# Gated cross-attention and FFN block: the query and key weights turned and copied one by one, float32 projections in halves by context columns

## The chip, the cores and the metric

One core of one Trainium2 chip. The metric is the device time of one execution in microseconds. A core has five engines with in-order instruction streams: TensorE (PE) for matrix products and transposes, VectorE (DVE), ScalarE (ACT), GpSimd (POOL) and SyncE (SP), which here issues most of the DMAs. They wait for each other by semaphores.

## The reference

Shapes: x is 4 x 512 x 512, the context 4 x 512 x 256, Wq and Wk 128 x 256, the FFN weight 512 x 512, all float32.

```python
query = einsum('bnc,dc->bnd', ctx, Wq) + bq
key = einsum('bnc,dc->bnd', ctx, Wk) + bk
attention = softmax(einsum('bnd,bmd->bnm', query, key), axis=-1)
x = x + tanh(g_xattn) * einsum('bln,bmn->blm', layernorm(x), attention)
out = einsum('bln,nk->blk', layernorm(x), weight) * scale
out = out * tanh(norm(out)) / (norm(out) + eps)
x = x + tanh(g_ffn) * out * minimum(0.99 / norm(out), 1)
```

## The kernel before

Four batches b = 0 to 3, each in four tiles of 128 rows. Per batch the context (512 x 256) is turned by PE into two tiles of 128 context columns (`turn_ctx`, L1073, j = 0 and 1), projected to query and key (`project`, L1084, i = 0 is the query, 1 the key), multiplied to four energy tiles (`energy`, L1103), and put through a softmax (row maximum on DVE, exponential on ACT). The probabilities and the normalized x are each split into two float16 parts, turned by transposing DMAs on SP's queue, and multiplied (`attend`). The sum with x is normalized, split, turned and multiplied with the FFN weight (`ffn`). A product of split parts takes three matmuls (L1065 to L1067).

Batches 0 and 1 are special in the front (`FULL = 2`): context, weights, query and key stay whole in float32 (`ct_full`, `wqk_full`, `qk_full`), and `project` does one float32 matmul for each of the two tiles of context columns (L1097).

Every engine's order is written out by hand, one call after another, and no engine goes past an instruction whose wait is not met. What bears on the change:

- ACT issues the DMAs of Wq and Wk (L557, L558) into the two halves of `wqk_rows`, then four small ones, then loads its table. Both weight DMAs count on one semaphore.
- PE begins with ten products of a zero tile (`keep_busy`, called fillers here, L1071), turns the two context tiles of batch 0, then all four 128-column pieces of Wq and Wk (`turn_weights_qk`, L1168) into one PSUM bank, does two more fillers, the projections of batch 0, turns context 1 and does the energies of batch 0. Turning context 2 and the projections of batch 1 follow.
- ACT copies the first turned context tile (`copy_ct`, L464), then all 512 columns of the turned weights (`copy_wqk`, L545), rounds them (`wqk_hi`, L549), splits x (L509) and copies the query with its bias (`copy_q`, L469).
- DVE, among the statistics of x, copies the second turned context tile (`copy_ct2`, L728), does x_parts (L759) and `wqk_lo` (L859), and then copies the key with its bias (`copy_k`, L734).
- SP issues context 0, the four x tiles of batch 0, contexts 1 and 2 and the FFN weight, in this order, before anything else.

`project` waits once, ahead of its first product, for both context tiles and for the weights:

```python
if b < FULL and i == 0:
    pe.wait_ge(ct_full_done, b + 1)
    pe.wait_ge(ct2_full_done, b + 1)
    pe.wait_ge(wqk_full_done, 1)
```

Of the kernel before, what the change touches and what calls it, by code (L numbers as in the profile page):

```python
# [11 lines left out]
ACT = mybir.ActivationFunctionType  # L12
# [14 lines left out]
def gated_block(nc, x, ctx, g_xattn, g_ffn, wq, bq, wk, bk, w, scale, out):  # L27
    P = 128
    B, S, N = x.shape
    C = ctx.shape[2]  # L30
    D = wq.shape[0]
    T = S // P
    CT = C // P
    assert (B, T, CT, D, N, S) == (4, 4, 2, P, T * P, T * P)
    LAST = B - 1
    FULL = 2

    with ExitStack() as stack:
# [9 lines left out]
        def sems(names):  # L48
            return [sem(n) for n in names.split()]
# [3 lines left out]
        wqk_rows = sbuf("wqk_rows", [P, 2 * C])  # L53
# [5 lines left out]
        ident = sbuf("ident", [P, P])  # L59
# [3 lines left out]
        wqk_full = sbuf("wqk_full", [P, 2 * C])  # L63
# [42 lines left out]
        def qk_bank(b, i):  # L106
            return (ffn_ps[0], ffn_ps[2])[i] if b in (1, 2) else (front_ps[2], front_ps[0])[i]
# [19 lines left out]

        w_turn_bank = ffn_ps[0]
        w_max_bank = ffn_ps[2]

        wqk_in, bias_in, gates_in, w_in, scale_in = sems("wqk_in bias_in gates_in w_in scale_in")
        ctx_in = [sem(f"ctx_in{b}") for b in range(B)]
# [315 lines left out]
        def _(act):  # L448
# [13 lines left out]
            def copy_ct(b, j):  # L462
                act.wait_ge(turned, CT * b + 1)
                act.activation(ct_full[:, b % 2, j, :], turn_bank(b, j)[:, :], ACT.Copy).then_inc(ct_full_done, 1)  # L464
# [23 lines left out]
            def sum_x(b, l):  # L488
                n = T * (b - 1) + l
                act.wait_ge(x_in[b][l], 16)  # L490
                if n == 0:
                    act.wait_ge(w_turned, 1)
                if n > 0:
                    act.wait_ge(x_sum_done, n)
                act.activation(x_junk[:, 0, :], x_rows[:, b, l, :], ACT.Copy, accum_out=x_sum[:, b, l:l + 1]).then_inc(x_sum_done, 1)
# [46 lines left out]

            def copy_wqk():
                act.wait_ge(w_turned, 1)
                act.activation(wqk_full[:, :], w_turn_bank[:, :], ACT.Copy).then_inc(wqk_full_done, 1)  # L545

            def weights_qk_hi():
                act.wait_ge(wqk_full_done, 1)
                act.activation(wqk_hi[:, :], wqk_full[:, :], ACT.Copy).then_inc(wqk_hi_done, 1)  # L549
# [6 lines left out]

            act.dma_start(wqk_rows[:, 0:C], wq).then_inc(wqk_in, 16)  # L557
            act.dma_start(wqk_rows[:, C:2 * C], wk).then_inc(wqk_in, 16)  # L558
            act.dma_start(b_q[:, :], bq.rearrange("(d a) -> d a", a=1)).then_inc(bias_in, 16)
            act.dma_start(b_k[:, :], bk.rearrange("(d a) -> d a", a=1)).then_inc(bias_in, 16)  # L560
            act.dma_start(gates[:, 0:1], g_xattn.rearrange("(a n) -> a n", a=1).to_broadcast([P, 1])).then_inc(gates_in, 16)
            act.dma_start(gates[:, 1:2], g_ffn.rearrange("(a n) -> a n", a=1).to_broadcast([P, 1])).then_inc(gates_in, 16)
            act.preload_act_table(ACT.Exp)
            copy_ct(0, 0)
            copy_wqk()
            weights_qk_hi()
            x_hi(0, 0)
# [495 lines left out]
        def _(pe):  # L1063
# [5 lines left out]
            def keep_busy(n, bank):  # L1069
                for i in range(n):  # L1070
                    pe.matmul(bank[:, :], warm[:, 0:P], warm[:, :], start=i == 0, stop=i == n - 1)  # L1071
# [12 lines left out]
            def project(b, i):  # L1084
                if b < FULL and i == 0:
                    pe.wait_ge(ct_full_done, b + 1)
                    pe.wait_ge(ct2_full_done, b + 1)
                    pe.wait_ge(wqk_full_done, 1)
                if b >= FULL and i == 0:
                    pe.wait_ge(ct_lo_done, CT * (b - FULL + 1))  # L1090
                    pe.wait_ge(wqk_lo_done, 1)
                if b == 2:
                    pe.wait_ge((q_full_done, k_full_done)[i], 2)
                for j in range(CT):
                    c = slice((i * CT + j) * P, (i * CT + j + 1) * P)
                    if b < FULL:
                        last = pe.matmul(qk_bank(b, i)[:, :], wqk_full[:, c], ct_full[:, b % 2, j, :], start=j == 0, stop=j == CT - 1)  # L1097
                        continue
                    last = split_product(qk_bank(b, i)[:, :], wqk_hi[:, c], wqk_lo[:, c], ct_hi[:, j, :], ct_lo[:, j, :],
                                         j == 0, j == CT - 1)  # L1100
                last.then_inc(qk_done, 1)

            def energy(b, m):  # L1103
# [60 lines left out]

            def turn_weights_qk():
                pe.wait_ge(wqk_in, 32)
                for i in range(T):
                    last = pe.transpose(w_turn_bank[:, i * P:(i + 1) * P], wqk_rows[:, i * P:(i + 1) * P], ident[:, :])  # L1168
                last.then_inc(w_turned, 1)
# [6 lines left out]
            pe.wait_ge(warm_done, 1)  # L1176
            keep_busy(10, pv_ps[0])
            pe.wait_ge(ident_done, 2)
            turn_ctx(0, 0)
            turn_ctx(0, 1)  # L1180
            turn_weights_qk()
            keep_busy(2, pv_ps[0])
            project(0, 0)
            project(0, 1)
            turn_ctx(1, 0)
# [5 lines left out]
            turn_ctx(2, 0)  # L1191
            project(1, 0)
            project(1, 1)
            turn_ctx(2, 1)
# [76 lines left out]
```

## Time and profile before

| what | value |
|---|---|
| three runs | 130.24, 130.76, 132.56 us; median 130.76 |
| the profiled execution | 130.24 us, its span 128.2 us |
| PE busy | 118.5 us, 92% of the span |
| DVE busy | 103.3 us, 81% |
| ACT busy | 82.5 us, 64% |
| POOL busy | 79.4 us, 62% |

The span runs from the first to the last instruction of the trace. Busy shares are averages over the whole span; the front, where PE, DVE, ACT and DMAs wait for one another, and the rest, which PE fills, have to be read apart.

### The profile page before, as it was taken

The numbers are of one execution on the slowest core, as the hardware profiler recorded it, in microseconds if no ns is written. First come the engines' busy times: TensorE is split into PE (matmuls) and PEld (weight loads), VectorE is DVE, ScalarE is ACT, GpSimd is POOL, SyncE is SP. The second block draws the span as 40 slices with busy tenths as digits, with TensorE's granted clock in tenths as the row PEclk, the third lists the DMA queues.
The fourth block names the chain that finished last, engine by engine and source line by source line (L and its number), as shares of the span: only waits on it lengthen the run. The fifth ranks groups of instructions, "written<-read, shape, count | busy, mean of one in ns | idle before, by whom it ended". The sixth has DMA issues, their size and how long they took to land.

```text
span 128.2 us, 1986 instructions
## 1 busy us (share of the span) xinstructions
PE 118.5 (92%) x517; PEld 57.9 (45%) x517; DVE 103.3 (81%) x241; ACT 82.5 (64%) x206; POOL 79.4 (62%) x149
## 2 busy tenths in 40 slices
PE   6989998999999889999999999999999999999920
PEld 2444453564644445745544444444444444445400
DVE  0069889999999967997999799779999487491962
ACT  0453799899999958969968959917444323423330
POOL 2056879562059762689899789988876566215110
PEclk9999999999999999999999999999999999999995
DMA  2989999799999985898898969998996845772062
GB/s 55 337 235 376 337 229 228 155 211 167 278 229 208 242 245 88 124 199 167 152 212 213 236 151 196 130 240 203 278 175 202 154 92 128 151 215 84 16 229 82
DMA packets 58042, 24.51 MB, mean 191 GB/s; under 512 B 50864, under 2 KB 53424, under 8 KB 58032
## 3 DMA queue, kind: packets, MB, share of 16 engines
q1 hardware_dynamic: 57024, 23.99, 83.8%
q10 hardware_dynamic: 1008, 0.40, 1.4%
q8 instruction: 4, 0.07, 0.2%
q14 instruction: 6, 0.05, 0.1%
HBM read 7.87 MB, written 4.19 MB: 94 GB/s over the span
## 4 chain that ended last, share of the span: by engine, by line
PE 58%; DVE 14%; DMA 4%; ACT 4%; SPq 3%; issue 2%; POOL 1%; POOLq 0%; DVEq 0%
PE ffn_ps L1065 10%; PE ffn_ps L1067 10%; PE ffn_ps L1066 10%; PE pv_ps L1065 8%; PE pv_ps L1066 7%; PE pv_ps L1067 7%; DVE p_parts L746 5%; DMA xt<-x_parts 4%; SPq L181 3%; DVE neg_max L738 2%; DVE w_max L830 2%; ACT probs L475 2%; PE front_ps L1067 1%; PE front_ps L1065 1%; PE front_ps L1066 1%
## 5 line engine op out<-in xcount | busy, mean ns | idle before, releaser
L1065 PE MATMUL pv_ps<-pt,xt 128*128 128x512 f16 x64 | 24.3, 379 | 1.3 <-DMA pt<-p_parts 0.7
L1066 PE MATMUL pv_ps<-pt,xt 128*128 128x512 f16 x64 | 24.3, 379 | 0.0
L1067 PE MATMUL pv_ps<-pt,xt 128*128 128x512 f16 x64 | 24.3, 379 | 0.0
L1065 PE MATMUL ffn_ps<-w_hi,zt 128*128 128x512 f16 x60 | 22.8, 379 | 0.0
L1066 PE MATMUL ffn_ps<-w_hi,zt 128*128 128x512 f16 x60 | 22.7, 379 | 0.0
L1067 PE MATMUL ffn_ps<-w_lo,zt 128*128 128x512 f16 x60 | 22.7, 379 | 0.0
L527 ACT ACTIVATE wqk_full<-ffn_ps,f_unit 128x512 bf16<-128x512 f32 x15 | 10.2, 681 | 11.8 <-PE ffn_ps L1067 11.8
L520 ACT ACTIVATE z_parts<-zn 128x512 f16<-128x512 f32 x15 | 9.4, 626 | 12.9 <-POOL zn L342 12.9
L318 POOL TENSOR_SCALAR xn<-x_rows,x_nm,x_rstd 128x512 f32<-128x512 f32 x16 | 13.8, 861 | 4.6 <-DVE x_parts L759 3.9
L342 POOL TENSOR_SCALAR zn<-y_rows,y_nm,y_rstd 128x512 f32<-128x512 f32 x16 | 15.3, 954 | 1.7 <-issue 1.5
L785 DVE TENSOR_TENSOR z_parts<-zn,z_parts 128x512 f16<-128x512 f32 x15 | 11.1, 748 | 3.5 <-ACT z_parts L520 3.3
L746 DVE SCALAR_TENSOR_TENSOR p_parts<-probs,p_factor,p_parts 128x512 f16<-128x512 f32 x16 | 13.2, 822 | 0.5 <-ACT p_parts L486 0.5
L509 ACT ACTIVATE x_parts<-xn 128x512 f16<-128x512 f32 x16 | 9.8, 619 | 3.9 <-POOL xn L318 3.9
L348 POOL TENSOR_TENSOR norm<-sq_sum,half 128x2 f32<-128x2 f32 (+1 forms) x9 | 6.4, 713 | 9.2 <-ACT wqk_full L527 9.2
L759 DVE TENSOR_TENSOR x_parts<-xn,x_parts 128x512 f16<-128x512 f32 x16 | 11.5, 716 | 0.5 <-ACT x_parts L509 0.5
L768 DVE SCALAR_TENSOR_TENSOR y_rows<-pv_ps,y_gate,x_rows 128x512 f32<-128x512 f32 x16 | 11.7, 738 | 0.0
L486 ACT ACTIVATE p_parts<-probs,p_factor 128x512 f16<-128x512 f32 x16 | 11.4, 716 | 0.1
L818 DVE SCALAR_TENSOR_TENSOR y_rows<-ffn_ps,f_all,y_rows 128x512 f32<-128x512 f32 x15 | 10.9, 741 | 0.0
L773 DVE BATCH_NORM_STATS2 y_bn<-y_rows 128x6 f32<-128x512 f32 x16 | 10.9, 681 | 0.0
L1065 PEld LDWEIGHTS pv_ps<-pt,xt 128*128 128x128 f16 x64 | 6.2, 98 | 10.1 <-issue 2.3
L307 POOL TENSOR_TENSOR x_rstd<-x_ve,minus_half 128x1 f32<-128x1 f32 x16 | 10.1, 634 | 1.0
L475 ACT ACTIVATE probs<-front_ps,neg_max 128x512 f32<-128x512 f32 x14 | 9.5, 678 | 1.6 <-DVE neg_max L738 1.4
(130 smaller groups left out, 233.6 us busy)
## 6 DMA issues: line engine op xcount, KB each, us to landing
x_rows<-in_x SPq DMA_DIRECT2D x16, 256.0 KB, 4.8
out<-y_rows SPq DMA_DIRECT2D x15, 256.0 KB, 2.3
ctx_rows<-in_ctx SPq DMA_DIRECT2D x4, 512.0 KB, 6.7
ws_rows<-in_L_ffn_weight SPq DMA_DIRECT2D x1, 1024.0 KB, 11.5
scale_all<-in_L_ffn_scale SPq DMA_DIRECT2D x1, 256.0 KB, 11.6
xt<-x_parts SPq DMA_TRANSPOSE x16, 3.7
pt<-p_parts SPq DMA_TRANSPOSE x16, 3.2
zt<-z_parts SPq DMA_TRANSPOSE x15, 3.2
```

What stands on the lines that cost most here:

```text
L318: pool.tensor_scalar(xn[:, l % 2, :], x_rows[:, b, l, :], x_nm[:, b, l:l + 1], x_rstd[:, b, l:l + 1], ALU.add, ALU.mult).then_inc(xn_done, 1)
L342: pool.tensor_scalar(zn[:, l % 2, :], y_rows[b % 2][:, l, :], y_nm[:, b, l:l + 1], y_rstd[:, b, l:l + 1], ALU.add, ALU.mult).then_inc(zn_d ...
L475: act.activation(probs[:, m, :], energy_bank(b, m)[:, :], ACT.Exp, bias=neg_max[:, b, m:m + 1], accum_out=exp_sum[:, b, m:m + 1]).then_inc ...
L486: act.activation(p_parts[:, m, 0, :], probs[:, m, :], ACT.Copy, scale=p_factor[:, b, m:m + 1]).then_inc(p_hi_done, 1)
L746: dve.scalar_tensor_tensor(out=p_parts[:, m, 1, :], in0=probs[:, m, :], scalar=p_factor[:, b, m:m + 1], in1=p_parts[:, m, 0, :], op0=ALU.m ...
L759: dve.tensor_tensor(x_parts[:, l, 1, :], xn[:, l % 2, :], x_parts[:, l, 0, :], ALU.subtract).then_inc(x_lo_done, 1)
L768: dve.scalar_tensor_tensor(out=y_rows[b % 2][:, l, :], in0=pv_ps[n % 2][:, :], scalar=y_gate[:, 0:1], in1=x_rows[:, b, l, :], op0=ALU.mult ...
L773: dve.bn_stats(y_bn[:, b, l, :], y_rows[b % 2][:, l, :]).then_inc(y_bn_done, 1)
L785: dve.tensor_tensor(z_parts[:, l, 1, :], zn[:, l % 2, :], z_parts[:, l, 0, :], ALU.subtract).then_inc(z_lo_done, 1)
L1065: pe.matmul(dst, lhs_hi, rhs_hi, start=start, stop=False)
L1066: pe.matmul(dst, lhs_lo, rhs_hi, start=False, stop=False)
L1067: return pe.matmul(dst, lhs_hi, rhs_lo, start=False, stop=stop)
```

## The change

Wq and Wk get a semaphore each. PE turns Wq before the context and Wk after it, two transposes each, into a PSUM bank each. The opening fillers are seven ahead of Wq and three behind it; the two fillers ahead of the projections are gone. ACT copies 256 columns of the turned weights at a time, the part of Wq ahead of the first context copy. `project` keeps only the split products of batches 2 and 3; for batches 0 and 1 `project_half(b, i, j)` does one float32 product, for one tile of context columns, with its own waits for that weight and that context tile. A wait on `w_turned` in `sum_x` and one on `wqk_full_done` in `weights_qk_hi` count to two.

```diff
-        w_turn_bank = ffn_ps[0]
+        w_turn_bank = ffn_ps[0], ffn_ps[2]
...
                 if n == 0:
-                    act.wait_ge(w_turned, 1)
+                    act.wait_ge(w_turned, 2)
...
-            def copy_wqk():
-                act.wait_ge(w_turned, 1)
-                act.activation(wqk_full[:, :], w_turn_bank[:, :], ACT.Copy).then_inc(wqk_full_done, 1)
+            def copy_wqk(i):
+                c = slice(i * C, (i + 1) * C)
+                act.wait_ge(w_turned, i + 1)
+                act.activation(wqk_full[:, c], w_turn_bank[i][:, c], ACT.Copy).then_inc(wqk_full_done, 1)
 
             def weights_qk_hi():
-                act.wait_ge(wqk_full_done, 1)
+                act.wait_ge(wqk_full_done, 2)
...
-            act.dma_start(wqk_rows[:, 0:C], wq).then_inc(wqk_in, 16)
-            act.dma_start(wqk_rows[:, C:2 * C], wk).then_inc(wqk_in, 16)
+            act.dma_start(wqk_rows[:, 0:C], wq).then_inc(wq_in, 16)
+            act.dma_start(wqk_rows[:, C:2 * C], wk).then_inc(wk_in, 16)
...
+            copy_wqk(0)
             copy_ct(0, 0)
-            copy_wqk()
+            copy_wqk(1)
             weights_qk_hi()
...
             def project(b, i):
-                if b < FULL and i == 0:
-                    pe.wait_ge(ct_full_done, b + 1)
-                    pe.wait_ge(ct2_full_done, b + 1)
-                    pe.wait_ge(wqk_full_done, 1)
...
-                    if b < FULL:
-                        last = pe.matmul(qk_bank(b, i)[:, :], wqk_full[:, c], ct_full[:, b % 2, j, :], start=j == 0, stop=j == CT - 1)
-                        continue
...
+            def project_half(b, i, j):
+                pe.wait_ge(wqk_full_done, i + 1)
+                pe.wait_ge((ct_full_done, ct2_full_done)[j], b + 1)
+                c = slice((i * CT + j) * P, (i * CT + j + 1) * P)
+                product = pe.matmul(qk_bank(b, i)[:, :], wqk_full[:, c], ct_full[:, b % 2, j, :], start=j == 0, stop=j == CT - 1)
+                if j == CT - 1:
+                    product.then_inc(qk_done, 1)
...
-            def turn_weights_qk():
-                pe.wait_ge(wqk_in, 32)
-                for i in range(T):
-                    last = pe.transpose(w_turn_bank[:, i * P:(i + 1) * P], wqk_rows[:, i * P:(i + 1) * P], ident[:, :])
+            def turn_weights_qk(i):
+                pe.wait_ge((wq_in, wk_in)[i], 16)
+                for j in range(i * CT, (i + 1) * CT):
+                    last = pe.transpose(w_turn_bank[i][:, j * P:(j + 1) * P], wqk_rows[:, j * P:(j + 1) * P], ident[:, :])
                 last.then_inc(w_turned, 1)
...
-            keep_busy(10, pv_ps[0])
+            keep_busy(7, pv_ps[0])
             pe.wait_ge(ident_done, 2)
+            turn_weights_qk(0)
+            keep_busy(3, pv_ps[0])
             turn_ctx(0, 0)
             turn_ctx(0, 1)
-            turn_weights_qk()
-            keep_busy(2, pv_ps[0])
-            project(0, 0)
-            project(0, 1)
+            turn_weights_qk(1)
+            project_half(0, 0, 0)
+            project_half(0, 0, 1)
+            project_half(0, 1, 0)
+            project_half(0, 1, 1)
...
-            project(1, 0)
-            project(1, 1)
+            project_half(1, 0, 0)
+            project_half(1, 0, 1)
+            project_half(1, 1, 0)
+            project_half(1, 1, 1)
```

The order of PE from its start to the energies of batch 0, before (`warm` is the zero tile of the fillers, `ident` the identity of the transposes, `front_ps`, `pv_ps` and `ffn_ps` PSUM banks):

```order
L1071 MATMUL pv_ps0<-warm 128x512 x9
L1081 MATMUL front_ps0<-ident,ctx_rows 128x128 [waits ctx_in0,ident_done]
L1081 MATMUL front_ps0<-ident,ctx_rows 128x128 x3
L1081 MATMUL front_ps1<-ident,ctx_rows 128x128 x4
L1168 MATMUL ffn_ps0<-ident,wqk_rows 128x128 [waits wqk_in]
L1168 MATMUL ffn_ps0<-ident,wqk_rows 128x128 x3
L1071 MATMUL pv_ps0<-warm 128x512 x2
L1097 MATMUL front_ps2<-ct_full,wqk_full 128x512 [waits wqk_full_done,ct2_full_done,ct_full_done]
L1097 MATMUL front_ps2<-ct_full,wqk_full 128x512
L1097 MATMUL front_ps0<-ct_full,wqk_full 128x512 x2
L1081 MATMUL pv_ps0<-ident,ctx_rows 128x128 [waits ctx_in1]
```

The same place now:

```order
L1073 MATMUL pv_ps0<-warm 128x512 x6
L1172 MATMUL ffn_ps0<-ident,wqk_rows 128x128 [waits wq_in,ident_done]
L1172 MATMUL ffn_ps0<-ident,wqk_rows 128x128
L1073 MATMUL pv_ps0<-warm 128x512 x3
L1083 MATMUL front_ps0<-ident,ctx_rows 128x128 [waits ctx_in0]
...
L1172 MATMUL ffn_ps2<-ident,wqk_rows 128x128 [waits wk_in]
L1172 MATMUL ffn_ps2<-ident,wqk_rows 128x128
L1103 MATMUL front_ps2<-ct_full,wqk_full 128x512 [waits ct_full_done,wqk_full_done]
L1103 MATMUL front_ps2<-ct_full,wqk_full 128x512 [waits ct2_full_done,wqk_full_done]
L1103 MATMUL front_ps0<-ct_full,wqk_full 128x512 [waits ct_full_done,wqk_full_done]
L1103 MATMUL front_ps0<-ct_full,wqk_full 128x512 [waits ct2_full_done,wqk_full_done]
```

Two of the four weight transposes stand ahead of the context's, in the middle of the fillers, and each of the four float32 products has waits of its own. The row left out is the other seven transposes of the context, as before.

The order of ACT from its table load to the query copy, before:

```order
L563 ACT_TABLE_LOAD
L464 ACTIVATE ct_full<-front_ps0 128x512 [waits turned]
L545 ACTIVATE wqk_full<-ffn_ps0 128x512 [waits w_turned]
L549 ACTIVATE wqk_hi<-wqk_full 128x512 [waits wqk_full_done]
L509 ACTIVATE x_parts<-xn 128x512 [waits xn_done]
L469 ACTIVATE qk_full<-front_ps2,b_q 128x512 [waits bias_in,qk_done]
```

and now:

```order
L564 ACT_TABLE_LOAD
L546 ACTIVATE wqk_full<-ffn_ps0 128x256 [waits w_turned]
L464 ACTIVATE ct_full<-front_ps0 128x512 [waits turned]
L546 ACTIVATE wqk_full<-ffn_ps2 128x256 [waits w_turned]
L550 ACTIVATE wqk_hi<-wqk_full 128x512 [waits wqk_full_done]
L509 ACTIVATE x_parts<-xn 128x512 [waits xn_done]
L469 ACTIVATE qk_full<-front_ps2,b_q 128x512 [waits bias_in,qk_done]
```

One copy of 512 columns became two of 256, one of them ahead of the context copy. The orders of DVE, POOL and SP are as before.

## Rows read from the trace of the kernel before

**Rows 1.** Chain of waits, 0 to 47 us: start, length (us), what.
```profile
36.17 1.01 SPq L181
...
40.67 5.29 DMA xt<-x_parts
...
46.01 0.39 PE pv_ps L1065
```

**Rows 2.** Stretch, length; busy PE, weight loads, DVE, ACT, POOL; PE clock granted, DMA, GB/s.
```profile
10.00:12.00 2.00, 1.80 (x5) 0.49 (x3) 1.99 (x6) 0.81 (x2) 1.30 (x4) 1.00 1.09 376
...
20.00:36.00 16.00, 15.41 (x63) 8.57 (x62) 15.97 (x27) 15.45 (x41) 7.29 (x12) 1.00 1.03 208
...
60.00:116.00 56.00, 56.00 (x260) 25.98 (x259) 47.88 (x119) 32.20 (x82) 41.99 (x76) 1.00 0.88 182
```

**Rows 3.** Instructions in order of time, 0 to 9 us: start, length, which.
```profile
0.73 0.42 ACTq L557 DMA_DIRECT2D wqk_rows<-in_L_xattn_Wq  x1
...
1.17 4.45 PE L1071 MATMUL pv_ps<-warm 128*128 128x512 bf16 x10 [1.17 <-DVE warm L861]
...
5.66 1.07 PE L1081 MATMUL front_ps<-ident,ctx_rows 128*128 128x128 f32 x8
6.33 0.60 ACT L464 ACTIVATE ct_full<-front_ps 128x512 f32<-128x512 f32 x1 [1.08 <-PE front_ps L1081]
...
6.57 0.60 PE L1168 MATMUL ffn_ps<-ident,wqk_rows 128*128 128x128 f32 x4
...
7.00 0.59 PE L1071 MATMUL pv_ps<-warm 128*128 128x512 bf16 x2
...
7.37 0.66 DVE L728 COPY ct_full<-front_ps 128x512 f32<-128x512 f32 x1
...
8.13 3.67 PE L1097 MATMUL front_ps<-ct_full,wqk_full 128*128 128x512 f32 x8 [0.53 <-DVE ct_full L728]
```

**Rows 4.** The same view, 9 to 14 us.
```profile
9.58 0.69 DVE L751 BATCH_NORM_STATS2 x_bn<-x_rows 128x6 f32<-128x512 f32 x1 [0.95 <-DMA x_rows<-in_x]
9.58 0.63 ACT L509 ACTIVATE x_parts<-xn 128x512 f16<-128x512 f32 x1 [1.12 <-POOL xn L318]
...
10.12 0.69 ACT L469 ACTIVATE qk_full<-front_ps,b_q 128x512 f32<-128x512 f32 x1
...
11.70 0.68 DVE L859 TENSOR_TENSOR wqk_lo<-wqk_full,wqk_hi 128x512 fp32r<-128x512 f32 x1
...
12.06 1.09 PE L1081 MATMUL pv_ps<-ident,ctx_rows 128*128 128x128 f32 x8 [0.25 <-DMA ctx_rows<-in_ctx]
...
12.40 0.72 DVE L734 TENSOR_SCALAR qk_full<-front_ps,b_k 128x512 f32<-128x512 f32 x1
...
13.26 2.81 PE L1117 MATMUL front_ps<-qk_full 128*128 128x512 f32 x6
```

**Rows 5.** Line L1071 by itself: nanoseconds least, median, most; first and last start.
```profile
L1071 PE MATMUL pv_ps<-warm x12: 379/634/634, 1.2 to 7.2; 128*128 128x512 bf16 x12
```

**Rows 6.** DMA issues: size, us from issue to landing.
```profile
wqk_rows<-in_L_xattn_Wq ACTq DMA_DIRECT2D x1, 128.0 KB, 3.4
wqk_rows<-in_L_xattn_Wk ACTq DMA_DIRECT2D x1, 128.0 KB, 4.7
```

**Rows 7.** Instructions in order of time, a copy of two columns on ACT.
```profile
13.99 0.19 ACT L553 ACTIVATE tanh_gates<-gates 128x2 f32<-128x2 f32 x1
```

**Rows 8.** Instructions in order of time, 16 to 22 us, around the projections of batch 1.
```profile
16.77 0.60 PE L1081 MATMUL pv_ps<-ident,ctx_rows 128*128 128x128 f32 x4
...
17.21 3.60 PE L1097 MATMUL ffn_ps<-ct_full,wqk_full 128*128 128x512 f32 x8
...
20.64 0.60 PE L1081 MATMUL pv_ps<-ident,ctx_rows 128*128 128x128 f32 x4
...
21.01 0.72 DVE L734 TENSOR_SCALAR qk_full<-ffn_ps,b_k 128x512 f32<-128x512 f32 x1
```

**Rows 9.** Chain of waits, 46 us on: four transposes in mid-kernel.
```profile
48.77 0.44 PE front_ps L1081 x4
```

More of the change, by code:

```diff
@@ L126, in z_bank @@
             return front_ps[l - (T - 1)]
-        w_turn_bank = ffn_ps[0]
+        w_turn_bank = ffn_ps[0], ffn_ps[2]
         w_max_bank = ffn_ps[2]
-        wqk_in, bias_in, gates_in, w_in, scale_in = sems("wqk_in bias_in gates_in w_in scale_in")
+        wq_in, wk_in, bias_in, gates_in, w_in, scale_in = sems("wq_in wk_in bias_in gates_in w_in scale_in")
         ctx_in = [sem(f"ctx_in{b}") for b in range(B)]
```

## Prediction

> **What bounds the kernel now.** I read the chain of waits first, then the engines' busy time by stretch, then the first 26 us in order of time. The chain [rows 1] runs through TensorE (PE) without a break from 46.01 us to the end of the FFN; PE is busy for all of the 56 us from 60 us on [rows 2]. What sets the 46.01 is a chain of DVE work, three transposing DMAs on SP's queue and one landing of xt. DVE is busy for 15.97 of the 16 us from 20 to 36 us [rows 2] and works in the order written. So an edit in the first 13 us is worth what it moves on DVE, and through DVE the 46.01.
>
> The change is all in front of that. The reader should see three things in the first 13 us. The projections start at 8.13, when DVE's copy of the second half of the turned context ends (7.37 + 0.66 = 8.03) [rows 3]; ACT's copy of the first half was there from 6.33 + 0.60 = 6.93. So the first half product could start about 1 us before the second. Next, nobody takes the result when it is ready [rows 4]: PE ends it at 8.13 + 3.67 = 11.80, but DVE, which must add the key bias, comes to that copy at 12.40, behind wqk_lo at 11.70. DVE's run of work there begins at 9.58, after a stop of 0.95 us that ended with a landing of x_rows. ACT's query copy at 10.12 stands behind x_parts, which began at 9.58. Last, between projections and energies PE has the eight transposes of context 1 [rows 4]: they start at 12.06, when that DMA lands, last until 13.15, and energy follows at 13.26. Copying the key ends at 13.12. Two chains that begin with input DMAs thus end at the same 13.1, and the projections are in neither.
>
> **The start of PE.** Fillers cost 0.424 us each at the start (4.45 for ten, the last 0.634 long [rows 3, 5]; (4.45 - 0.634) / 9). Seven end their slots at 1.17 + 7 x 0.424 = 4.14. Wq is issued at 0.73 and lands 3.4 later [rows 3, 6], at 4.13, so the new first wait is met as it is reached. Two transposes follow. They take 0.114 each in the trace (5.66 to 6.57 for eight), and 0.23 if the clock is still at its lower level, as the fillers' 634 ns against 379 later [rows 5] says it is (1.2 against 2.4 GHz; at 10 to 12 us the granted clock reads 1.00, the upper level [rows 2]). To 4.60, then, and three fillers to 5.87. The context's transposes start at 5.66 now, so this costs 0 (fillers end faster) to 0.21; I take 0.21. Wk is issued right behind Wq (0.73 + 0.42 = 1.15) and lands 4.7 later, at 5.85: before its turn.
>
> **The copies.** The context's eight transposes run 5.87 to 6.78, the two of Wk to 7.01. ACT's first context copy moves from 6.33 to 6.54 and ends at 7.14. DVE's copy of the second half is held at 7.37 by its own x statistics, not by PE, so it does not move. One ACT copy of 512 columns becomes two of 256. No row has that form: with 0.60 for 512 columns [rows 3] and 0.19 for two [rows 7] a straight line gives 0.39. The pair costs 0.78 instead of 0.60; the bounds are 0.60 (pure columns) and 1.20 (each as long as the old one). Either way it is hidden: the first copy falls into the time before 6.33, when ACT has nothing but a table load, and the second ends by about 7.6, while its user, the third half product, cannot start before 8.99. Cover gone, the price would be 0.18.
>
> **The projections.** One float32 product takes 0.858 (17.21 to 20.64 for four [rows 8]). The first starts at 7.14 + 0.10 = 7.24 (0.10 is what lay between 8.03 and 8.13) and ends its columns at 8.10. The second starts at 8.13 as before, then 8.99 and 9.85, end 10.71, plus the 0.24 of drain that the old 3.67 shows over 4 x 0.858: key ready at 10.95 instead of 11.80. Gain on PE 0.85, which is one product. It lands in waiting time: query at 9.23 (8.99 + 0.24), 0.9 us before ACT takes it at 10.12; key 1.45 us before DVE reaches it, and PE stands idle from 10.71 to 12.06 for context 1, where it was idle for 0.25. Value at 13.26: 0, unless a DMA was earlier. The two fillers at 7.00 that go away (0.59) stood in waiting time too.
>
> **The second use, context 1.** Each half product now carries its own two waits, four times. All are met long before. What a met wait costs is in the rows: the old product at 17.21 carries three, and starts 0.44 after the four transposes began at 16.77, which is 4 x 0.11, so nothing is lost; the transposes at 20.64, with one, follow 4 x 0.858 after 17.21, again nothing. Bounds for the four: 0 below, since they stand in the same order behind the same energies, and 4 x 0.10 above, if each lost what a real release took at 8.13. I take 0, the nearer row. If it were 0.4, DVE's key copy at 21.01, which now starts 0.37 after that product's last columns (20.64), would move by up to 0.4, and DVE has nothing to hide it with: this is the only place where a small price would reach the end.
>
> **Sum.** 0.21 at the start, hidden; -0.85 on the projections, hidden; 0.18 on ACT, hidden; 0 (to 0.4) at 17 us. Against the profiled execution's 130.24 (its span is 128.2) that is 130.24, with 0.4 as the upper end. That execution was the fastest of three, whose median is 130.76. A sum of 0 on the one is 130.24 and on the other 130.76; I forecast the middle, 130.5.
>
> **Where a rule of the skill speaks against it.** In the trace the twelve transposes from 5.66 on are followed by fillers at 379 ns, the length of the fast ones, so a run of 1.34 us of transposes did not lower the clock [rows 3, 5]; in mid-kernel four transposes take the same 0.44 [rows 9]. The Trainium skill, TensorE: Matmul & The Clock Gate, section Part 4: PE-mode transpose, says that transposes do not count as busy for the clock gate in the way products do. By that rule, the break that the Wq transposes now make in the opening fillers could delay the rise of the clock, and the time would be rival two's; by the rows it is 130.5. The trace neither shows nor excludes such a break.
>
> **Rival one: the projections are on the path after all.** If x tile 2 and context 1 land earlier than in the profiled run (they are DMAs, and both need it), the 0.85 comes through to 13.26 and by DVE to 46.01: 130.24 - 0.85 = 129.4. Against it: both landings, and DVE's x_parts and wqk_lo ahead of the key copy. Chance 0.08.
>
> **Rival two: PE stays at its lower clock level through the projections.** For it: the opening fillers, which are at the low rate until 5 us or later, are broken up, two are gone before the projections, and PE idles more. From 5.87 all doubles: ten transposes of 0.23 end at 8.17, four products of 1.72 at 15.05, key at 15.3. DVE's copy moves from 12.40 to 15.3, 2.9 later, and DVE, full from 20 to 36 us, hands that on: 133.1, which is 2.2% slower. It decides once the key is later than 12.40, that is, when more than 1.45 us are lost; a clock that rises midway costs between 0 and 2.9. Against it: the total of ten opening fillers is as before, and the stretch without a full product, 5.87 to 7.24, is as long as the present one, 5.62 to 7.00. Chance 0.07.
>
> **Rival three: Wq lands late.** PE now waits for it before the context, where it waited after. Everything up to the key moves with it, and 1.35 us are covered (10.71 to 12.06). With Wk's 4.7 for Wq it would be 5.43, 1.3 late: still covered. At 2 us late the loss is 0.65, 130.9. Chance 0.05.
>
> **How the numbers follow.** The forecast has 0.80. The range, 129.4 to 132.3, takes in rival one, rival three, the 0.4 at 17 us on top of the median (131.2), and part of rival two; it also allows for the run of before at 132.56. Over 2% (about what a measurement of this kernel can tell from no change) is 2.6 us: only rival two at its full price goes there, and scatter, 0.07; faster by as much has no mechanism, 0.02; the rest, 0.91.
>
> **What would show it right or wrong.** Right: a first half product near 7.2 and a second at 8.13, last columns at about 10.7, PE idle over 1 us before the context 1 transposes at about 12.06, key copy on DVE within 0.2 of 12.40, first energy at about 13.26, first attend product at about 46. Wrong: opening transposes or products at twice their length (rival two); PE waiting for Wq's DMA after 4.2 (rival three); gaps between the half products at 17 us; an energy at 12.5 or earlier (rival one).

## The result, and the profile after

The changed kernel took 132.16 us (median of 20 executions) against 131.54 for the kernel before: ratio 1.008, 95% interval 1.0056 to 1.0103. That is within 2% and within the forecast range, but it is a loss clear of the scatter, and no loss was forecast. Four later comparisons of the same two kernels gave 0.9994, 1.0034, 1.003 and 1.0061; the plain mean of the five is 1.004, or 0.5 us. Every comparison leaves out executions that lie more than 1.5% above the fastest of their kernel, in the later four 17 of 48 of the changed kernel and 8 of 133 of the kernel before, so a ratio can be smaller than that of two medians.

First the profiled execution of the changed kernel (132.07 us, span 130.0) in order of time: start, length, which. It answers to [rows 3, 4 and 8].

```profile
4.54 0.41 PE L1172 MATMUL ffn_ps<-ident,wqk_rows 128*128 128x128 f32 x2 [0.20 <-DMA wqk_rows<-in_L_xattn_Wq]
...
4.79 0.81 PE L1073 MATMUL pv_ps<-warm 128*128 128x512 bf16 x3
...
5.25 0.38 ACT L546 ACTIVATE wqk_full<-ffn_ps 128x256 f32<-128x256 f32 x1
...
5.88 1.09 PE L1083 MATMUL front_ps<-ident,ctx_rows 128*128 128x128 f32 x8 [0.28 <-DMA ctx_rows<-in_ctx]
...
7.22 0.39 ACT L546 ACTIVATE wqk_full<-ffn_ps 128x256 f32<-128x256 f32 x1
...
7.31 3.95 PE L1103 MATMUL front_ps<-ct_full,wqk_full 128*128 128x512 f32 x8
...
7.65 0.66 DVE L730 COPY ct_full<-front_ps 128x512 f32<-128x512 f32 x1
...
12.18 0.72 DVE L736 TENSOR_SCALAR qk_full<-front_ps,b_k 128x512 f32<-128x512 f32 x1
...
12.59 1.09 PE L1083 MATMUL pv_ps<-ident,ctx_rows 128*128 128x128 f32 x8 [1.32 <-DMA ctx_rows<-in_ctx]
...
13.52 2.74 PE L1121 MATMUL front_ps<-qk_full 128*128 128x512 f32 x6
...
17.39 3.60 PE L1103 MATMUL ffn_ps<-ct_full,wqk_full 128*128 128x512 f32 x8
17.64 5.85 POOL L325 TENSOR_TENSOR ws_rows<-ws_rows,scale_all 128x512 f32<-128x512 f32 x4 [1.84 <-DMA scale_all<-in_L_ffn_scale]
...
17.96 1.50 DVE L748 SCALAR_TENSOR_TENSOR p_parts<-probs,p_factor,p_parts 128x512 f16<-128x512 f32 x1
...
19.46 1.68 DVE L748 SCALAR_TENSOR_TENSOR p_parts<-probs,p_factor,p_parts 128x512 f16<-128x512 f32 x1
...
20.83 0.60 PE L1083 MATMUL pv_ps<-ident,ctx_rows 128*128 128x128 f32 x4
...
21.73 0.73 DVE L736 TENSOR_SCALAR qk_full<-ffn_ps,b_k 128x512 f32<-128x512 f32 x1
```

The front did what the diff says. The first half product starts at 7.31 (forecast 7.24) instead of 8.13, the projections end at 11.26 (forecast 10.95) instead of 11.80, and PE then stands idle for 1.32 us until context 1 lands, where it stood for 0.25 [rows 4]. The end is 0.54 us earlier and not 0.85, because the second half product waits for DVE's copy of the second context half, which ends at 7.65 + 0.66 = 8.31 here and ended at 8.03 before. The first energy is at 13.52, not earlier than 13.26.

The same view of the kernel before, at the place that the prediction did not ask about:

```profile
16.93 5.86 POOL L325 TENSOR_TENSOR ws_rows<-ws_rows,scale_all 128x512 f32<-128x512 f32 x4 [0.91 <-DMA scale_all<-in_L_ffn_scale]
...
17.97 0.77 DVE L746 SCALAR_TENSOR_TENSOR p_parts<-probs,p_factor,p_parts 128x512 f16<-128x512 f32 x1
...
19.27 1.15 DVE L746 SCALAR_TENSOR_TENSOR p_parts<-probs,p_factor,p_parts 128x512 f16<-128x512 f32 x1 [0.45 <-ACT p_parts L486]
...
21.69 1.64 DVE L746 SCALAR_TENSOR_TENSOR p_parts<-probs,p_factor,p_parts 128x512 f16<-128x512 f32 x1
```

DVE reaches its first p_parts at the same time in both, 17.96 and 17.97, in spite of the later energy. Then it loses 0.72 us (second key copy at 21.73 against 21.01 [rows 8]), because the same instruction takes 1.50 instead of 0.77. What differs is how it meets POOL. POOL's scaling of the FFN weights, four operations, starts when `scale_all` lands, at 17.64 and 16.93, so p_parts begins 0.32 us after it in the one and 1.04 us after it in the other. What this does is taken up at the run e_scale8 below.

The chain of waits of the changed kernel, 0 to 48 us, answers to [rows 1]:

```profile
3.64 8.91 DMA ctx_rows<-in_ctx
...
12.59 1.09 PE pv_ps L1083 x8
13.68 1.73 PE front_ps L1121 x4
...
19.54 1.60 DVE p_parts L748
...
36.17 0.66 DVE p_parts L748
36.86 1.60 SPq L181
...
41.86 5.78 DMA xt<-x_parts
...
47.69 0.39 PE pv_ps L1067
```

It now begins with the landing of context 1, and no projection is in it. From 36 us on this execution lost another 1 us, behind DVE's work: from the end of DVE's p_parts (36.17 + 0.66 = 36.83) over the DMA queue's part and the landing of xt to the first product of attend it is 47.69 - 36.83 = 10.86 us, against 46.01 - 36.17 = 9.84 before. From the first product of attend to the end it is 82.31 us here and 82.19 before.

### The profile page after: what moved, and what is told of

Its sections match the earlier page's. It is cut to its first block, busy times and chain, and to the rows that moved or that the text cites. A ratio compares the mean times of both kernels' runs of the same rounds, so it can differ in the third digit from the quotient of the medians.

```text
span 130.0 us, 1989 instructions
## 1 busy us (share of the span) xinstructions
PE 118.0 (91%) x515; PEld 57.4 (44%) x515; DVE 104.3 (80%) x241; ACT 82.6 (64%) x207; POOL 80.6 (62%) x149
## 4 chain that ended last, share of the span: by engine, by line
PE 59%; DVE 17%; DMA 11%; SPq 6%; issue 3%; ACT 1%; POOLq 0%; POOL 0%; DVEq 0%
PE ffn_ps L1067 10%; PE ffn_ps L1069 10%; PE ffn_ps L1068 10%; PE pv_ps L1067 7%; PE pv_ps L1068 7%; PE pv_ps L1069 7%; DMA ctx_rows<-in_ctx 7%; DVE p_parts L748 6%; DMA xt<-x_parts 4%; DVE neg_max L740 3%; SPq L181 3%; SPq L164 2%; DVE w_max L832 2%; PE front_ps L1069 1%; PE front_ps L1067 1%
## 5 line engine op out<-in xcount | busy, mean ns | idle before, releaser
L748 DVE SCALAR_TENSOR_TENSOR p_parts<-probs,p_factor,p_parts 128x512 f16<-128x512 f32 x16 | 14.4, 902 | 0.0
```

The source lines that it names most:

```text
L748: dve.scalar_tensor_tensor(out=p_parts[:, m, 1, :], in0=probs[:, m, :], scalar=p_factor[:, b, m:m + 1], in1=p_parts[:, m, 0, :], op0=ALU.m ...
```

## The experiments

**Is it scatter, and which part of the change is it?** First both kernels again, then each part alone. The theory called landings says that the change is hidden and that the profiles differ by when the inputs arrive.

The kernel before, unchanged:

> The kernel before, once more, as a measure of scatter: ratio 1.000 within 0.5%. Theory landings (the time between the two profiles went with input DMAs that landed later, context 1 at 12.54 instead of 12.01, the FFN scale at 17.6 instead of 16.9, and with the stops of DVE behind POOL's weight scaling that followed): this profile's context 1 and POOL weight scaling begin anywhere between those two pairs, and its span goes with them. Theory PE order (the new order of PE itself costs): both stay at 12.0 and 16.9.

Measured: 0.9987 (0.9959 to 1.0015). Context 1 was turned at 12.93 and POOL started at 17.80, both later than in either of the two profiles that the expectation names. So the profile on which the prediction rests was an execution with unusually early inputs: of the 16 profiles with the gate DMAs in their old place, POOL starts earliest in it.

The changed kernel, unchanged:

> The changed kernel once more, on the same chip: ratio 1.005 to 1.010. Theory landings: a second profile with other landings, the 0.7 us on DVE between 18 and 21 us present only if POOL's weight scaling starts at 17.4 or later. Theory PE order: landings as in the kernel before and the loss still there.

Measured: 0.9994 (0.9963 to 1.0024), not the 1.005 to 1.010 expected; POOL started at 18.00, p_parts took 1.27 and 1.68.

Only the halves:

```diff
-            project(0, 0)
-            project(0, 1)
+            project_half(0, 0, 0)
+            project_half(0, 0, 1)
+            project_half(0, 1, 0)
+            project_half(0, 1, 1)
```

(the same for batch 1, with weights and fillers as before)

> Only the projections of batches 0 and 1 are cut into four products with waits of their own; weights and fillers as before. Theory halves (the pieces or their earlier end cost): ratio 1.006 to 1.010. Theory weights (the split copies, the transposes ahead of the context and the fillers cost): 1.000, within 0.3%. Theory landings without any tie to the code: 1.000.

Measured: 1.001 (0.9981 to 1.004). Cutting the projections costs nothing clear of the scatter.

Only the weights one by one, with `project` whole (the other lines of this part are those of the change):

```diff
...
+            turn_weights_qk(0)
+            keep_busy(3, pv_ps[0])
             turn_ctx(0, 0)
             turn_ctx(0, 1)
-            turn_weights_qk()
-            keep_busy(2, pv_ps[0])
+            turn_weights_qk(1)
             project(0, 0)
...
```

> Only Wq and Wk one by one (two semaphores, transposes on both sides of the context, two copies, fillers 7 and 3); the projections whole. Theory weights: ratio 1.006 to 1.010. Theory halves: 1.000, within 0.3%.

Measured: 1.0023 (0.9992 to 1.0053), which is within the 0.3% of theory halves. As the whole change measured 0.9994 beside it, these runs had no cost to divide between the parts.

**What sets the front?** Four runs side by side. The changed kernel again:

> The changed kernel a third time. Theory landings (the change itself is hidden; the profiles differ by when the inputs land, and DVE at 21 us stands 3.5 us behind the start of POOL's weight scaling, as in all six profiles so far): ratio 1.000, within 0.4%; first product of attend 82.2 to 82.5 us before the end of the span. Theory cost (the change costs its 0.8% every time, the second comparison missed it): 1.005 to 1.010.

Measured: 1.0034 (0.9996 to 1.0072), attend 82.22 us before the end.

The stop of PE filled:

```diff
             project_half(0, 1, 1)
+            keep_busy(8, pv_ps[0])
             turn_ctx(1, 0)
```

> The changed kernel with eight fillers (1.7 us) after the last half product, where PE is idle for 1.3 to 2.2 us until context 1 lands. Theory idle (the longer idle of PE lets its clock fall, and this is what the change costs): ratio 0.4 to 0.8% below the changed kernel of this call, and products behind context 1 at their shortest. Theory landings: the same as the changed kernel, within 0.3%.

Measured: 1.0027 (1.0 to 1.0054), the same as the changed kernel beside it. The idle time of PE is not what the compared executions pay for.

The projections held back on purpose:

```diff
             turn_weights_qk(1)
+            keep_busy(12, pv_ps[0])
             project_half(0, 0, 0)
```

> The changed kernel with twelve fillers (2.6 us) ahead of the first half product, so that the key is ready near 13.4 instead of 10.8 and the first energy 0.1 to 0.5 us later. Theory landings: DVE still meets its copy of the second key 3.5 us or a little more behind the start of POOL's scaling, and the ratio is that of the changed kernel within 0.3%. Theory path (the projections set the front): 2 us later, ratio 1.015.

Measured: 1.0025 (0.9996 to 1.0054). The products started at 10.17, 2.9 us later than in the changed kernel, DVE waited 0.68 us for the key, the first energy came at 14.70, and the time did not move. The expectation on the second key copy was wrong: it came 5.5 us after POOL's start (17.67 and 23.16), not 3.5 to 4.1. The p_parts behind it found POOL finished and took 0.73 instead of 1.67, which paid most of that back. The projections have more than 2 us of slack.

POOL's scaling cut down:

```diff
-                pool.tensor_tensor(ws_rows[:, j, :], ws_rows[:, j, :], scale_all[:, :], ALU.mult).then_inc(ws_done, 1)
+                pool.tensor_tensor(ws_rows[:, j, 0:8], ws_rows[:, j, 0:8], scale_all[:, 0:8], ALU.mult).then_inc(ws_done, 1)
```

> The changed kernel with POOL's weight scaling cut to 8 of 512 columns, so the FFN weights are wrong beyond them; all waits stay. Theory landings: POOL no longer stops DVE, p_parts takes 0.75 each instead of 1.3 to 1.7, DVE reaches the second key copy 1 us or more earlier, and the time falls by 1 to 2.5 us (0.98 to 0.992). If PE or the transposing DMAs set the start of attend by themselves: 1.000.

Measured: 0.9931 (0.99 to 0.9962). In order of time:

```profile
17.91 0.68 POOL L325 TENSOR_TENSOR ws_rows<-ws_rows,scale_all 128x8 f32<-128x8 f32 x4 [1.89 <-DMA scale_all<-in_L_ffn_scale]
...
18.39 0.75 DVE L748 SCALAR_TENSOR_TENSOR p_parts<-probs,p_factor,p_parts 128x512 f16<-128x512 f32 x1
...
21.45 0.75 DVE L736 TENSOR_SCALAR qk_full<-ffn_ps,b_k 128x512 f32<-128x512 f32 x1 [0.41 <-PE ffn_ps L1103]
22.12 0.74 DVE L748 SCALAR_TENSOR_TENSOR p_parts<-probs,p_factor,p_parts 128x512 f16<-128x512 f32 x1
```

p_parts is 0.75 long without POOL beside it, so the 1.3 to 1.7 elsewhere is time in which DVE stands behind POOL, and it is on the path. The gain is smaller than expected (0.98 to 0.992). In this profile the second key copy comes 3.54 us behind POOL's start instead of 4.09, after waiting 0.41 us for PE's projections of batch 1, which are the next limit.

How DVE stands behind POOL is seen when POOL's operations are taken one at a time in narrow windows of the same view. The first two of the profile after, and the first two of the profile before:

```profile
17.64 1.27 POOL L325 TENSOR_TENSOR ws_rows<-ws_rows,scale_all 128x512 f32<-128x512 f32 x1 [1.84 <-DMA scale_all<-in_L_ffn_scale]
18.87 1.72 POOL L325 TENSOR_TENSOR ws_rows<-ws_rows,scale_all 128x512 f32<-128x512 f32 x1
```

```profile
16.93 1.27 POOL L325 TENSOR_TENSOR ws_rows<-ws_rows,scale_all 128x512 f32<-128x512 f32 x1 [0.91 <-DMA scale_all<-in_L_ffn_scale]
18.15 1.71 POOL L325 TENSOR_TENSOR ws_rows<-ws_rows,scale_all 128x512 f32<-128x512 f32 x1
```

They end at 18.91 and 20.59, and at 18.20 and 19.86. The p_parts that began in them end at 19.46 and 21.14, and at 18.74 and 20.42: 0.54 to 0.56 us behind the operation's end each time, whenever they began. A p_parts that begins late in a POOL operation is therefore short (0.77), one that begins early is long (1.50), and the end is the same distance behind POOL's start. The Trainium skill, SBUF — State Buffer, section SBUF: two separate sides, has the rule: the port pair that DVE and GpSimd share is an exclusive lock held for a whole instruction. The trace agrees: p_parts does not end before POOL's operation has, and POOL's operations take 1.27 by themselves and 1.71 or 1.72 when they follow one that a p_parts waited for.

Six of the profiles side by side (starts in us, from the views in order of time and the chains):

| run | context 1 turned | first energy | POOL scaling | second key copy | attend | span |
|---|---|---|---|---|---|---|
| before | 12.06 | 13.26 | 16.93 | 21.01 | 46.01 | 128.2 |
| c_before | 12.93 | 14.11 | 17.80 | 21.89 | 47.36 | 129.6 |
| e_halves | 13.13 | 14.06 | 17.99 | 22.07 | 47.18 | 129.4 |
| after | 12.59 | 13.52 | 17.64 | 21.73 | 47.69 | 130.0 |
| c_after | 12.96 | 14.03 | 18.00 | 22.09 | 46.99 | 129.2 |
| c_after2 | 13.44 | 14.36 | 18.34 | 22.43 | 47.78 | 130.0 |

The second key copy stands 4.08 to 4.09 us behind POOL's start in all six, whatever the first energy does. POOL starts when the last of the loads at the head of SP's queue lands. So with these landings the FFN scale sets DVE, and energies that come earlier are worth nothing there.

**Why do the inputs land late?** In windows of 2 us the last column, GB/s, falls in the middle of the loads, though loads are still outstanding. The columns are stretch, length, busy time of PE, weight loads, DVE, ACT and POOL, granted clock, DMA share, GB/s. Of c_before:

```profile
6.00:8.00 2.00, 1.61 (x14) 1.14 (x12) 1.60 (x4) 1.39 (x3) 0.48 (x3) 1.00 0.85 216
8.00:10.00 2.00, 2.00 (x5) 0.98 (x6) 0.55 (x2) 1.04 (x3) 1.18 (x2) 1.00 0.57 159
10.00:12.00 2.00, 1.63 (x4) 0.38 (x2) 1.49 (x5) 0.64 (x2) 0.97 (x4) 1.00 0.85 291
12.00:14.00 2.00, 1.07 (x8) 0.86 (x8) 1.96 (x5) 0.25 (x1) 1.91 (x2) 1.00 1.08 388
```

The two DMAs that spread a gate over 128 partitions (0.5 KB each, four bytes a partition) are outstanding just then: issued at 2.6 and 3.3, landed 6.9 and 8.2 later. They were moved behind the loads, in both kernels:

```diff
             load_x(1, 1)
+            sp.dma_start(gates[:, 0:1], g_xattn.rearrange("(a n) -> a n", a=1).to_broadcast([P, 1])).then_inc(gates_in, 16)
+            sp.dma_start(gates[:, 1:2], g_ffn.rearrange("(a n) -> a n", a=1).to_broadcast([P, 1])).then_inc(gates_in, 16)
             turn_p(0, 0)
...
-            act.dma_start(gates[:, 0:1], g_xattn.rearrange("(a n) -> a n", a=1).to_broadcast([P, 1])).then_inc(gates_in, 16)
-            act.dma_start(gates[:, 1:2], g_ffn.rearrange("(a n) -> a n", a=1).to_broadcast([P, 1])).then_inc(gates_in, 16)
...
-            gate_tanh()
             x_hi(0, 2)
...
             square_x(1, 0)
+            gate_tanh()
             exp(1, 0)
```

On the kernel before:

> The kernel before with the two DMAs that spread a gate over 128 partitions issued from SP behind load_x(1, 1) instead of from ACT at 2.6 us, and their tanh 9 us later on ACT. Theory small packets (the fall of the DMA rate from 380 to about 200 GB/s between 6 and 10 us comes from these packets of four bytes): the rate stays above 300 GB/s from 6 us on, POOL's weight scaling starts 1 us or more earlier than the 17.4 mean of the kernel before, ratio 0.990 to 0.995. Theory other load (the fall has another cause): rate and start unchanged, ratio 1.000.

Measured: 0.9922 (0.9886 to 0.9958), median 130.63. On the changed kernel:

> The same two edits on the changed kernel. Theory small packets: 0.990 to 0.995 as well, and against the kernel just before it within 0.3% if the change of this case is hidden; if the earlier projections were held back by the landing of context 1, it gains up to 0.8 us on it. Theory cost: 0.4 to 0.8% above it.

Measured: 0.9889 (0.9845 to 0.9933), median 129.78: faster than both kernels of the case. The windows of e_gates_after:

```profile
6.00:8.00 2.00, 1.88 (x12) 1.24 (x12) 1.12 (x3) 1.35 (x3) 0.08 (x1) 1.00 0.99 303
8.00:10.00 2.00, 1.93 (x5) 0.84 (x5) 2.00 (x6) 0.38 (x2) 1.66 (x5) 1.00 1.08 386
10.00:12.00 2.00, 2.00 (x11) 1.15 (x10) 1.77 (x5) 1.09 (x2) 1.74 (x4) 1.00 1.10 367
```

The fall from 6 to 10 us is gone and POOL starts at 15.70 (15.78 in e_gates_before). The fixed distance to the second key copy is gone too, 5.66 us here and 5.83 in e_gates_before, because POOL's first operation is over before DVE comes to p_parts. Now the projections matter. The instructions in order of time, e_gates_before:

```profile
8.53 3.67 PE L1097 MATMUL front_ps<-ct_full,wqk_full 128*128 128x512 f32 x8 [0.56 <-DVE ct_full L728]
...
12.04 1.04 PE L1081 MATMUL pv_ps<-ident,ctx_rows 128*128 128x128 f32 x8
...
12.24 0.75 DVE L734 TENSOR_SCALAR qk_full<-front_ps,b_k 128x512 f32<-128x512 f32 x1 [0.20 <-PE front_ps L1097]
...
13.14 2.38 PE L1117 MATMUL front_ps<-qk_full 128*128 128x512 f32 x5
```

and e_gates_after:

```profile
7.30 3.98 PE L1103 MATMUL front_ps<-ct_full,wqk_full 128*128 128x512 f32 x8
...
11.12 1.04 PE L1083 MATMUL pv_ps<-ident,ctx_rows 128*128 128x128 f32 x8
...
11.85 0.72 DVE L736 TENSOR_SCALAR qk_full<-front_ps,b_k 128x512 f32<-128x512 f32 x1
...
12.71 2.81 PE L1121 MATMUL front_ps<-qk_full 128*128 128x512 f32 x6 [0.55 <-DVE qk_full L736]
```

With early inputs DVE waits 0.20 us for PE in the old form and not in the new one, and the first energy comes 0.43 us earlier. Beside them ran the changed kernel and the kernel before:

> The changed kernel a fourth time. Theory landings: 1.000 to 1.004. Theory cost: 1.005 to 1.010. Either way DVE copies the second key 4.1 us behind the start of POOL's weight scaling, and attend of batch 0 starts 82.2 to 82.5 us before the end.

Measured: 1.003 (0.999 to 1.0071); second key copy 4.09 behind POOL's start (17.35 and 21.44).

> The kernel before, once more in the same call, for the scatter: 1.000 within 0.4%. If the landings are the same for both kernels, POOL's weight scaling starts between 16.9 and 18.4 here too.

Measured: 0.9981 (0.9947 to 1.0015); POOL started at 17.87.

**Is the small cost steady, and does the gain with early inputs repeat?** Four more side by side:

> The changed kernel a fifth time; so far 1.008, 0.9994, 1.0034 and 1.0030. Theory small cost (0.3 to 0.5%, on every chip): 1.002 to 1.006. Theory scatter of landings between calls: anywhere from 0.998 to 1.008, and then POOL's weight scaling in this profile starts where the ratio says: before 17.6 for a low one, behind 18.0 for a high one.

Measured: 1.0061 (1.0022 to 1.0101). POOL started at 18.37 in its profile, as theory scatter has it for a high ratio, but that profile is of an execution of 133.26 us whose clock fell (last section).

> Only Wq and Wk one by one, a second time (1.0023 before). Theory small cost in this part: 1.002 to 1.005, and no less than the changed kernel of this call by more than 0.2%. Theory scatter: 1.000 within 0.3%.

Measured: 1.0057 (1.002 to 1.0094). That is clear of 1.000 and as much as the 1.0061 of the whole change beside it, so here the cost is in this part. POOL started at 17.67 in its profile, between the two bounds that theory scatter named, so it does not decide whether late landings have a share.

> The kernel before with the gate DMAs behind load_x(1, 1), a second time (0.9922 before). Theory small packets: 0.990 to 0.995, DMA rate above 250 GB/s in every microsecond from 3 to 13, POOL's weight scaling near 15.8. The key copy on DVE then waits for PE.

Measured: 0.9966 (0.9925 to 1.0007), median 130.57, above the 0.990 to 0.995 expected; POOL at 15.52, the key copy waiting for PE as expected.

> The same on the changed kernel, a second time (0.9889 before). If the projections become the late ones once the inputs land early: 0.2 to 0.5% below e_gates_b2, first energy 0.3 to 0.5 us earlier than there. If the change costs something of its own: equal to it or above.

Measured: 0.9912 (0.9877 to 0.9947), median 130.14, first energy at 12.47 against 12.93. Both times the changed form is the faster one by 0.3% and 0.5%, though the intervals of each pair overlap.

**What in the weights part costs?** The last two. The stop filled a second time:

> The changed kernel with eight fillers behind the last half product, a second time (1.0027 before). In the profile of c_after4 PE stood idle from 11.1 to 13.4 us and its granted clock was then 0.54 from 14 to 16 us, and the six products at 14.4 took 4.32 us instead of 2.8. Theory idle (the stop of PE that the earlier projections leave is long enough for the clock to fall in some executions): with the stop filled no execution has a mean granted clock under 0.986. Theory small cost: the ratio stays 1.002 to 1.006 all the same, since that cost is also there in executions whose clock did not fall.

Measured: 1.0053 (1.0012 to 1.0094). The small cost is there with the stop filled, as theory small cost says. Theory idle missed as it was worded: two of the twelve executions had a mean granted clock under 0.986 (0.985 and 0.984). That does not refute it. Of the 48 executions of the changed kernel in the four later comparisons, 16 have a mean granted clock of 0.985 or less, against 3 of 133 of the kernel before beside them; with the stop filled (e_fill and e_fill2) it is 2 of 24, and with the gate DMAs moved, where PE has no such stop (e_gates_after and e_gates_a2), 0 of 18. (Where a profile's clock falls only at the end of the kernel, its mean is 0.986 to 0.998.) So low clocks are frequent with the stop and rarer with it filled. The stop is not all there is to it: e_gates_before and e_gates_b2, which have no such stop, have 4 of 24.

The changed kernel with the old fillers:

```diff
-            keep_busy(7, pv_ps[0])
+            keep_busy(10, pv_ps[0])
             pe.wait_ge(ident_done, 2)
             turn_weights_qk(0)
-            keep_busy(3, pv_ps[0])
             turn_ctx(0, 0)
             turn_ctx(0, 1)
             turn_weights_qk(1)
+            keep_busy(2, pv_ps[0])
```

> The changed kernel with the fillers as they were (ten at the start, two ahead of the projections). Theory fillers (moving them costs the 0.2 to 0.5% that the compared executions show): ratio 1.000, within 0.3%. Theory weights (the split turning and copying does): 1.003 to 1.006.

Measured: 1.0145 (1.0071 to 1.022), above both theories, from six executions. The cost does not go away with the old fillers, so as far as six executions tell, moving them is not what costs. Why it is larger here is not shown.

## Why the prediction was right or wrong, point by point

- **The projections, right in the main.** The first product came 0.82 us earlier. The end came 0.54 earlier in this profile, and the 0.85 of the sum between c_after and c_before (10.78 and 11.63). It was worth 0 at the first energy, for the two reasons given: the landing of context 1 and DVE's queue. e_late shows it from the other side, and e_halves alone is 1.001.
- **Rival one, right as a mechanism, at half its price.** It named its condition, an earlier landing of x and of context 1. The runs with the gate DMAs moved make that condition true. The first energy then comes 0.43 and 0.46 us earlier with the change, where rival one had 0.85, because it waits for DVE's key copy (0.55 in e_gates_after). The time is 0.3 and 0.5% lower, with intervals that overlap.
- **The second use, right.** Four products with two met waits each take 17.39 to 20.83 here, 0.86 each as in [rows 8].
- **Where it failed: the sum.** "0.21 at the start, hidden" and "0.18 on ACT, hidden" were the terms of the split weights. That part alone measured 1.0023 and 1.0057, which is 0.3 and 0.7 us of 131.3, where 0 was forecast; only the second is clear of 1.000. Both terms went as worked out (fillers to 5.60, two copies of 0.38 and 0.39, the second ending at 7.61), so no profile shows the cost in them; it is in something that the prediction did not list.
- **A cover that was taken as free.** The prediction counts the 1.35 us in which PE waits for context 1 as cover. That stop was 1.32 to 2.29 us long in the five profiles of the changed kernel, and executions with a low clock became frequent (counted at e_fill2): 16 of 48, which took 132.73 to 135.01 us. One profile shows the clock falling behind that stop (last section); that the stop brings the others is likely and not shown. Rival two had the clock, but only up to the projections and not behind them.
- **Where the reading stopped short.** "What sets the 46.01 is a chain of DVE work" was true but not traced back far enough. DVE's p_parts of 0.77, 1.15 and 1.64 in one profile should have been asked about: the same instruction on the same tile with three lengths means that it waits inside. Behind it stand POOL and the landing of the FFN scale.
- **Rivals two and three.** Nothing in the profile of the changed kernel shows rival two (fillers behind Wq 0.22 apart, the granted clock at 1.00 up to 126 us). The spacing is the better sign of the two, since the column reads 1.00 from 0 us on, also where the first seven fillers are 0.42 apart. A clock that falls behind the projections is in c_after4. Wq landed 3.1 to 4.0 us after its issue in all profiles. The sign of rival three, PE waiting for Wq after 4.2, did show: it waited 0.20 us, until 4.54. That is far inside the cover.

What stays open is what in the split weights costs 0.2 to 0.6%. The profiles differ more among themselves, by landings and by the transposing DMAs (attend 28.99 to 30.05 us behind POOL's start in the table), than the two kernels do, so no row can be named for it. The 0.8% of the first comparison is at the high end of five values that scatter more than their intervals allow. The chip alone does not explain that: 1.003 and 1.0061 come from one chip, 0.9994 and 1.0034 from two others, and the chip of the first comparison is not on record.

## What to carry to other kernels

An engine that finishes earlier gains nothing while its readers wait for a DMA: before an edit is priced, follow each reader back to a landing and compare several executions, because one profile may be the lucky one. Where one instruction on equal tiles has several lengths, look at what the neighbouring engine runs beside it. A stop of PE that covers a cost may not be free: look at the granted clock of many executions, not of one. In this kernel, small DMAs that spread a few bytes over all partitions belong behind the large loads that the start of the kernel waits for.

## What the runs showed of the hardware that was not expected

With the two gate DMAs of 0.5 KB in their old place the DMA rate between 8 and 10 us is 159 to 282 GB/s in sixteen profiles; with them behind the loads it is 369 to 386 in four. The time of the four runs is 0.3 to 1.1% below that of the kernel before. Whether the size of their packets or their place on ACT's queue does it was not tried apart. Nor were the other things that the edit moves: ACT's table load starts at 2.63 instead of 3.96, and the tanh of the gates comes later.

The clock can fall early in this kernel. In the profile of c_after4, an execution of 133.26 us, PE stood idle for 2.29 us and then turned context 1 before the energies:

```profile
13.36 1.26 PE L1083 MATMUL pv_ps<-ident,ctx_rows 128*128 128x128 f32 x8 [2.29 <-DMA ctx_rows<-in_ctx]
14.41 4.32 PE L1121 MATMUL front_ps<-qk_full 128*128 128x512 f32 x6
```

In windows of 2 us:

```profile
12.00:14.00 2.00, 0.64 (x6) 0.64 (x7) 2.00 (x5) 0.63 (x1) 1.76 (x4) 1.00 1.08 393
14.00:16.00 2.00, 2.00 (x7) 1.08 (x5) 1.35 (x3) 1.52 (x4) 1.76 (x4) 0.54 1.25 378
16.00:18.00 2.00, 2.00 (x4) 0.86 (x3) 0.79 (x2) 0.78 (x2) 0.37 (x1) 0.61 1.01 181
```

The granted clock is 0.54 of 2.4 GHz from 14 to 16 us, that is mostly the lower level, 1.2 GHz, and the six records of energy products take 4.32 us instead of 2.81. In c_after and c_after2, with stops of 2.18 and 2.28 us at the same place, it stayed at 1.00, so the length of the stop alone does not decide it. In the other executions with a low mean clock no profile shows where it fell.
